# Expert layers as one stage with a region per expert, and spiking layers with counts in PSUM

## The diff under test

`stage_route` and `stage_experts` become one block, `stage_moe`. The shared expert is worked position by position (8 groups x 4 slices of hidden features), with the transposes of later tiles and the routing of earlier groups between; its up products use two banks, and counts of earlier picks run on from group to group (`before_me`), so that a group's rows can be scattered once it is routed. Each expert has a region of 4608 rows in DRAM for its tokens, blanked behind its last row, and a table gives each block its first row and expert. Normalising and x's second parts stay with VectorE there. In the spiking stage ScalarE normalises (with a shift from GpSimd) and copies each transposed tile to SBUF as well, VectorE makes the second parts of x once per group from there, the spike counts are held in PSUM, and the transposes and up products share two banks where there were four.

```diff
-def stage_route(...):                      # and stage_experts(...)
+def stage_moe(nc, core, stage, x1, x2, xn, route, router, first_up, first_dn, up_dram, dn_dram, NE, load=None):
+    PARTS = ((0, 4), (4, 8), (8, 16), (16, 24), (24, 32))
+    def tiles_at(pos):
+        g, f = pos // FT, pos % FT
+        if g < 2:
+            return range(TT + 8 * g + 2 * f, TT + 8 * g + 2 * f + 2)
+        t = TT + 16 + TT * (g - 2) + f
+        return range(t, t + 1) if t < T else range(0)
+    def group_at(half):
+        if 0 <= half < 4:
+            return half
+        return 4 + (half - 4) // 2 if half >= 4 and half % 2 == 0 and half < 2 * G - 4 else None
...
         @block.sync
+            sp.wait_ge(table_done, 1)
+            for e in range(E):
+                row = sp.value_load(blank_at[0:1, e:e + 1], min_val=0, max_val=E * REGION - N)
+                sp.dma_start(slots_x[bass.ds(row, N), :].rearrange("(p r) d -> p (r d)", p=P), blank[:, :]).then_inc(blanked, 16)
+            sp.wait_ge(table_done, 2)
+            sp.wait_ge(blanked, 16 * E)
             sp.wait_ge(scattered, 16 * 2 * T)
...
         @block.gpsimd
+            for g in range(G):
+                pool.wait_ge(slot_done, g + 1)
+                for t in range(g * TT, (g + 1) * TT):
+                    for k in range(2):
+                        at = bass.IndirectOffsetOnAxis(ap=slot_x[:, k, t:t + 1], axis=0)
+                        pool.indirect_dma_start(slots_x[:, :], at, xn[:, t, :], None).then_inc(scattered, 16)
...
         @block.tensor
+            def x_transposes(t):
+                pe.wait_ge(xn_ready, t + 1)
+                if t > 1:
+                    pe.wait_ge(x2_done, t - 1)
...
+            def routing(half):
+                ranked, seen = group_at(half - 2), group_at(half - 1)
...             # ranks of one group, turned logits of the next, logits of a third
-            for g in range(G):
-                ups(g, ...); downs(g, g == 0)
+            for pos in range(POS):
+                for t in tiles_at(pos):
+                    x_transposes(t)
+                if pos + 2 < POS:
+                    shared_up(pos + 2)
+                if pos % 2:
+                    routing(pos // 2)
+                shared_down(pos)
...
         @block.vector
+            for pos in range(POS):
+                if pos % FT == 0 and pos:
+                    add_shared(pos // FT - 1)
+                for t in tiles_at(pos):
+                    x_turned_rest(t)
+                if pos + 2 < POS:
+                    for t in tiles_at(pos + 2):
+                        normalise(t)
+                    split(pos + 2)
+                if pos in (1, 5):
+                    part(3 + pos // 5)
+                if pos % 2:
+                    routing(pos // 2)
+            add_shared(G - 1)
             turned_rest(0, 0)
+            shares()
...
 def stage_spikes(...):
-    HT, UT = 4, 3
+    HT, BANKS = 4, 2
+    BEFORE_REST = 7
-        y, mem, leak, spk = (s.sb(n, [P, TT, D]) for n in ("y", "mem", "leak", "spk"))
-        hp = [s.ps(f"hp{f}", [P, N]) for f in range(UT)]
-        trp = s.ps("trp", [P, N])
+        y, mem, leak = (s.sb(n, [P, TT, D]) for n in ("y", "mem", "leak"))
+        bank = [s.ps(f"bank{k}", [P, N]) for k in range(BANKS)]
+        spk = s.ps("spk", [P, TT, D])
...
+        def wait_free(pe, use):             # a bank is free once its last use was read
+            if place[use] >= BANKS:
+                kind, n = uses[place[use] - BANKS]
+                pe.wait_ge(relu_done if kind == "up" else xt_done, n + 1)
...
         @block.scalar
             def turned_out(t):
                 act.wait_ge(tr_done, t + 1)
+                new = turned(t).rearrange("p (c n) -> p c n", c=DC)
+                act.activation(x1[:, :, columns(t)], new, ACT.Copy).then_inc(x1_done, 1)
+                if t >= TT:
+                    act.wait_ge(x2_done, min(t // TT, G - 2) if t < T - TT // 2 else G - 2)
+                act.activation(xt[:, :, t % TT * P:(t % TT + 1) * P], new, ACT.Copy).then_inc(xt_done, 1)
+            def normalise(t):
+                if t < T:
+                    act.wait_ge(shift_done, t // TT + 1)
...
+                    act.activation(xn[:, t % TT, :], x[:, t, :], ACT.Identity, bias=shift[:, t:t + 1],
+                                   scale=rstd[:, t:t + 1]).then_inc(xn_ready, 1)
...
         @block.gpsimd
-                    pool.tensor_tensor(ln["rstd"][:, at], var[:, at], half_neg[:, :], ALU.pow).then_inc(rstd_done, 1)
+                    pool.tensor_tensor(rstd[:, at], var[:, at], half_neg[:, :], ALU.pow).then_inc(rstd_done, 1)
+                    pool.wait_ge(rstd_done, q + 1)
+                    pool.tensor_tensor(shift[:, at], less_mean[:, at], rstd[:, at], ALU.mult).then_inc(shift_done, 1)
...
         @block.vector
-            def rest(t):
+            def rest(g):
+                at, tiles = groups[g]
+                dve.wait_ge(xt_done, at + tiles)
...
+                dve.tensor_tensor(x2[:, :, cols], xt[:, :, own], x1[:, :, cols].bitcast(F32), ALU.subtract).then_inc(x2_done, 1)
...
             for g in range(1, G):
-                for k in range(TT):
-                    neuron_steps(g - 1, done, EARLY[k])
-                    ...
-                        rest(groups[g + 1][0] + k)
-                        normalise(groups[g + 1][0] + k + TT)
-                        arrive((g + 3) * TT + k)
-                neuron_steps(g - 1, done, L)
+                if (g + 2) * TT < T:
+                    part(g + 2)
+                neuron_steps(g - 1, 0, BEFORE_REST)
+                if g + 1 < G:
+                    rest(g + 1)
+                neuron_steps(g - 1, BEFORE_REST, L)
```

More of the change, by code:

```diff
@@ L45 @@
 BLOCKS = 23
+REGION = 4096 + BLOCK
+TAIL = BLOCKS - 4096 * 2 // BLOCK
+ROWS = 8 * REGION + TAIL * BLOCK
 CONSTANTS = ("ident", "cols", "iota")
[L49 to L94, removed]
 def dve_normalise(dve, out, x, ln, t):
@@ L360, in stage_experts @@
-def stage_experts(nc, core, stage, x1, x2, xn, route, first_up, first_dn, up_dram, dn_dram, NE, gather):
-    T, x = core["T"], core["x"]
     F = up_dram.shape[2] // DC
@@ L452, in _, with shared_up @@
         @block.tensor
         def _(pe):
+            def x_transposes(t):
+                pe.wait_ge(xn_ready, t + 1)
+                if t > 1:
+                    pe.wait_ge(x2_done, t - 1)
+                for c in range(DC):
+                    mm = pe.transpose(turned_tile(t)[:, c, :], xn[:, t, c * P:(c + 1) * P], core["ident"][:, :])
+                mm.then_inc(turned, 1)
+            def shared_up(n):
+                g, f = n // FT, n % FT
+                if f == 0:
+                    pe.wait_ge(x2_done, (g + 1) * TT)
+                if n == 0:
+                    pe.wait_ge(first_split, 1)
+                if n > 1:
+                    pe.wait_ge(act_done, n - 1)
+                at, k = group_columns(g), 0
+                for w, v in ((up1, x1), (up1, x2), (up2, x1)):
+                    for c in range(DC):
+                        mm = pe.matmul(hp[n % 2][:, :], w[:, c * F + f * P:c * F + (f + 1) * P], v[:, c, at],
+                                       start=(k == 0), stop=(k == 5))
+                        k += 1
+                mm.then_inc(hp_ready, 1)
@@ new lines, in shared_down @@
+            def shared_down(n):
+                g, f = n // FT, n % FT
+                if n == 0:
+                    pe.wait_ge(first_split, 2)
+                if f == 0 and g:
+                    pe.wait_ge(y_taken, g * 2)
+                pe.wait_ge(h_split, n + 1)
+                for t in range(TT):
+                    for k, (a, b) in enumerate(((h1, dn1), (h1, dn2), (h2, dn1))):
+                        mm = pe.matmul(yp[t // 2][:, t % 2, :], a[:, f, t * P:(t + 1) * P], b[:, f * D:(f + 1) * D],
+                                       start=(f == 0 and k == 0 and t % 2 == 0), stop=(f == FT - 1 and k == 2),
+                                       skip_group_check=True)
+                    if f == FT - 1 and t % 2:
+                        mm.then_inc(yp_ready, 1)
@@ new lines, in logits @@
+            def logits(g):
+                pe.wait_ge(x2_done, (g + 1) * TT)
+                pe.wait_ge(rw_split, 2)
+                if g:
+                    pe.wait_ge(lgT_done, g)
+                k = 0
+                for w, v in ((rw1, x1), (rw1, x2), (rw2, x1)):
+                    for c in range(DC):
+                        mm = pe.matmul(lgTp, w[:, c, :], v[:, c, group_columns(g)], start=(k == 0), stop=(k == 5))
+                        k += 1
+                mm.then_inc(router_done, 1)
@@ new lines, in routing @@
+            def routing(half):
+                ranked, seen = group_at(half - 2), group_at(half - 1)
+                if half in events:
+                    if events.index(half):
+                        pe.wait_ge(misc_read, events.index(half))
+                    if ranked is not None:
```

(153 more changed lines are left out.)

629 lines of the change are left out of this document (277 added, 352 removed).

## The program it belongs to

```python
def _L0_ffn_ref(x, router_w, router_b, w_up, w_down, shared_w_up, shared_w_down):
    logits = xt @ router_w.T + router_b
    probs = jax.nn.softmax(logits, axis=-1)
    top_vals, top_idx = jax.lax.top_k(probs, TOPK)          # TOPK = 2
    top_vals = top_vals / jnp.sum(top_vals, axis=-1, keepdims=True)
    combine = jnp.sum(jax.nn.one_hot(top_idx, E) * top_vals[..., None], axis=1)
    h = jnp.einsum('td,efd->tef', xt, w_up)
    y = jnp.einsum('tef,edf->ted', jax.nn.silu(h), w_down)
    out = jnp.einsum('ted,te->td', y, combine)
    hs = jnp.einsum('td,sfd->tsf', xt, shared_w_up)
    out = out + jnp.einsum('tsf,sdf->td', jax.nn.silu(hs), shared_w_down)

def _L1_ffn_ref(x, W_fc, W_proj):
    h = jnp.square(jax.nn.relu(jnp.einsum('bsd,fd->bsf', x, W_fc)))
    y = jnp.einsum('bsf,df->bsd', h, W_proj)
    def step(mem, _):
        reset = spike_fn(mem - 1.0)                          # 1 where above 0
        mem_new = 0.9 * mem + y - reset
        return (mem_new, spike_fn(mem_new - 1.0))
    _, spks = jax.lax.scan(step, jnp.zeros_like(y), None, length=5)
    return jnp.sum(spks, axis=0) / 5

x = x + 0.5 * L0_ffn(layernorm(x))       # stage 'moe'
x = x + L0_attn(layernorm(x))            # 'lin'
x = x + 0.5 * L0_ffn(layernorm(x))       # 'moe'
x = x + 0.5 * L1_ffn(layernorm(x))       # 'spike'
x = x + L1_attn(layernorm(x))            # 'soft'
x = x + 0.5 * L1_ffn(layernorm(x))       # 'spike'
```

## Baseline

| what | value |
|---|---|
| median of 3 | 3605.1 us |
| the profiled execution's own time | 3605.64 us |
| its span in the trace | 3603.6 us |
| mean granted clock of TensorE | 0.942 |
| busy: TensorE, VectorE, ScalarE, GpSimd | 3226.5, 2447.5, 2022.0, 1094.4 us |
| normalise (first expert layer) to first shared matmul | 27.4 to 79.5 us |
| first shared matmul to first matmul of a routed block | 79.5 to 175.1 us |
| last stores of blocks, second expert layer | 1280.1 us |
| first and last spike step, both spiking layers | 1357.5 and 3599.0 us |

### Its profile

How to read it: one execution, slowest core, us unless ns; L and a number is a source line. 1 busy time by engine, 2 the same in 40 slices (tenths; PEclk the granted TensorE clock), 3 DMA queues, 4 the chain that set the end, 5 groups by cost and what they waited for, 6 DMA issues and landing times. The chain is left out here.

```text
span 3603.6 us, 70800 instructions
## 1 busy us (share of the span) xinstructions
PE 3226.5 (90%) x25849; PEld 2115.9 (59%) x25849; DVE 2447.5 (68%) x3704; ACT 2022.0 (56%) x3991; POOL 1094.4 (30%) x1139
## 2 busy tenths in 40 slices
PE   4999969995999967875699999999999999999897
PEld 3899969994889856764233333333334333333786
DVE  6343456646343449883688888888788888883599
ACT  2355522222355534542177777777687777777564
POOL 1666543311756666532010101010101111010254
PEclk8999989996999979987599999999899999999998
DMA  5355420000255521014010101000000101000000
GB/s 204 117 173 176 152 61 28 25 4 13 94 176 173 174 86 33 15 69 152 20 32 3 31 6 28 11 24 15 16 24 12 28 8 31 2 2 5 24 18 30
DMA packets 122444, 206.71 MB, mean 57 GB/s; under 512 B 18544, under 2 KB 75888, under 8 KB 122096
## 3 DMA queue, kind: packets, MB, share of 16 engines
q1 hardware_dynamic: 109808, 168.53, 14.3%
q0 software_dynamic: 12288, 33.57, 2.9%
HBM read 127.58 MB, written 73.92 MB: 56 GB/s over the span
## 5 line engine op out<-in xcount | busy, mean ns | idle before, releaser
L2095 DVE TENSOR_REDUCE soft4h_top<-soft4h_ap 128x2 f32<-128x1024 f32 (+3 forms) x1152 | 1257.7, 1133 | 269.6 <-PE soft4h_ap L1916 180.8
L2053 ACT ACTIVATE soft4h_p<-soft4h_st 128x512 f32<-128x512 f32 (+3 forms) x2304 | 1175.3, 560 | 358.0 <-PE soft4h_st L1978 303.7
L1978 PE MATMUL soft4h_st<-soft4h_qs,soft4h_ks 50*128 50x512 f32 (+3 forms) x2304 | 787.6, 444 | 3.3 <-issue 3.3
L1916 PE MATMUL soft4h_ap<-soft4h_ks,soft4h_qs 48*128 48x512 f32 (+3 forms) x2304 | 711.7, 446 | 71.2 <-DMA soft4h_ks<-soft_qk_parts 41.6
L2002 PE MATMUL soft4h_op<-soft4h_p,soft4h_vh 128*17 128x256 f32 (+1 forms) x8704 | 713.9, 382 | 8.7 <-ACT soft4h_op_sb L2063 8.1
L1978 PEld LDWEIGHTS soft4h_st<-soft4h_qs,soft4h_ks 50*128 50x128 f32 x2304 | 338.0, 186 | 491.5 <-ACT soft4h_p L2053 392.3
L547 DVE TENSOR_TENSOR experts_h<-experts_h 128x512 fp32r<-128x512 f32 x248 | 211.7, 867 | 398.3 <-ACT experts_h L521 398.3
L1916 PEld LDWEIGHTS soft4h_ap<-soft4h_ks,soft4h_qs 48*128 48x128 f32 x2304 | 313.3, 190 | 143.6 <-DVE soft4h_top L2095 90.1
L468 PE MATMUL experts_yp<-moe_first,experts_h 128*128 128x256 f32 x1984 | 364.5, 282 | 0.0
L2002 PEld LDWEIGHTS soft4h_op<-soft4h_p,soft4h_vh 128*17 128x17 f32 x8704 | 151.5, 95 | 315.3 <-ACT soft4h_p L2053 152.2
L468 PEld LDWEIGHTS experts_yp<-moe_first,experts_h 128*128 128x128 f32 x1984 | 308.7, 188 | 0.7
(11 more groups left out here) (248 smaller groups left out, 5004.7 us busy)
## 6 DMA issues: line engine op xcount, KB each, us to landing
moe_raw<-in_up SPq DMA_DIRECT2D x48, 512.0 KB, 3.4
moe_raw<-in_dn SPq DMA_DIRECT2D x48, 512.0 KB, 6.1
experts_xr<-slots_x SPq DMA_DIRECT2D x46, 512.0 KB, 4.4
slots_y<-moe_xn SPq DMA_DIRECT2D x46, 512.0 KB
soft_qk_parts<-soft4p_parts SPq DMA_DIRECT2D x32, 512.0 KB, 2.9
soft4h_qs<-soft_qk_parts SPq DMA_DIRECT2D x384, 32.0 KB
slots_x<-route_blank SPq DMA_DIRECT2D x23, 512.0 KB, 14.9
soft4h_ks<-soft_qk_parts SPq DMA_DIRECT2D x128, 64.0 KB
```

The costliest lines, as they stand in the source:

```text
L1916: return pe.matmul(ap[slot][:, h, 0:width], qs[k][b:b + KA, t * P:(t + 1) * P], ks[k][b:b + KA, c * N:c * N + width], start=True, stop=c ! ...
L1978: pe.matmul(bank[h][:, lo:N], ks[k][b:b + KS, kt * P:(kt + 1) * P], qs[k][b:b + KS, g * N + lo:(g + 1) * N], start=True, stop=True).then_i ...
L2053: act.activation(p[i % P_RING][:, h, lo:N], st[(2 * i + h) % ST_RING][:, lo:N], ACT.Exp, scale=SCALE).then_inc(m["exp_done"], 1)
L2095: dve.reduce_max(top[g % 2][:, :, t % TG, c:c + 1], ap[slot][:, :, 0:width], AX_X).then_inc(m["a_free"], 1)
```

## Expected

TensorE, with routing and shared expert in series, was taken to bound the expert layers, VectorE the spiking layers. Savings of 37 + 32 (expert) and 32 + 14 (spiking) sum to 115 us: 3490 us, 3450 to 3545 in 8 of 10 cases.

## Timing with the edit

Run time stayed within half a per cent, down by 0.33%.

| | before | after |
|---|---|---|
| median | 3608.77 us (20 runs) | 3598.14 us (20 runs) |
| ratio to before | | 0.9967, 95% interval 0.9958 to 0.9977 |
| profiled execution, its span | 3605.64, 3603.6 us | 3596.98, 3595.1 us |
| mean granted clock | 0.942 | 0.943 |

What follows compares the result with a forecast made beforehand.

Steps and rivals of the forecast that it cites:

- the sum for the joined stage: First expert layer: 15 us start, 115 us of TensorE work, 8 us for VectorE; first block near 138 us, 37 us earlier.
- the routed blocks don't change: Both expert layers: the routed blocks themselves were claimed to stay as they were, with no saving.
- The rival named in the prediction: Expert and spiking layers: blocks start no earlier and spiking groups cost more, 3625 us; slower by over 0.2% given 0.05.
- Its first half: Expert layers: VectorE's in-order chain through routing and scatters starts the routed blocks no earlier.
- Its second half: Spiking layers: two banks in place of four, with ScalarE in every hand-over, cost each group 1 to 2 us.
- normalising leaves VectorE: Spiking layers: VectorE no longer normalises, saving 4 x 0.708 us a group.
- The count's term: Spiking layers: a count falls from 1.518 us to the 1.213 us of an operation reading PSUM, four a group.
- Second parts per group: Spiking layers: making x's second parts once per group saves VectorE about 0.5 us a group.
- the room that was forecast: Spiking layers: ScalarE takes over about 3 us a group, for which it has room.

## Afterwards

### Why the prediction was wrong

**The direction was right, the size a tenth of the forecast.** Forecast were 115 us and 3490 us; measured are 10.6 us and 3598.14 us, outside the range of 3450 to 3545 us. The forecast gave the expert layers 37 and 32 us, the spiking layers 32 and 14.

**The expert layers are the main cause.** The step that failed is the sum for the joined stage: about 115 us of TensorE's work behind a start of 15 us, with 8 us added for VectorE and nothing for any other wait, so that routed products start near 138 us. They start at 175.9 us, and the sum's terms measure 16.6 us for the start, 127.8 us for the work and 31.5 us in which TensorE stands still. So the largest error is the waits, 31.5 us against 8. The work was 13 us too small as well, and the trace before showed it: 115 was the sum of 30.5 us up to 69 us and about 85 us for the shared expert, but from 79.5 us, where the shared expert starts, to 175.1 us TensorE was busy 93.6 us, 126 us with what lies ahead of that.

In the second expert layer, of the 161 us that routing and shared expert took before, only 161 - 125.6 = 35 us were not TensorE's, and the forecast took 32 of them as saved. The joined stage has its own standstills: 8.7 us for the shared expert's down weights, 9.5 us for PSUM banks that VectorE frees behind its routing operations, and 13.4 us from the last shared product to the first routed one, where it had been 3 us, because blank stores and the rows' read come in turn behind a table that is ready only then. The layer's stretch grew from 160.7 to 174.3 us. In the first layer TensorE's first product came 19.1 us earlier (8.8 instead of 27.9 us), as it no longer waits for all of x, and this only made up for the same loss. With the new expert layers and the old spiking layers the kernel took 1.0072 of the time before (1.0046 to 1.0098). With the down weights split earlier, the finished group added to x ahead of the routing operations and no blank stores behind the table, all three in the changed kernel, it took 0.9842 (0.9821 to 0.9862) instead of 0.9967, some 45 us less: a good two fifths of the 104 us that went missing. The first routed product then comes at 154.9 us; of the 17 us still above the forecast, 11 are TensorE's work (125.6 us busy) and 5 its waits (12.8 us).

That the routed blocks don't change was off by little: they took 1.6 and 3.3 us more, and no run shows why.

**The rival named in the prediction** was that VectorE's in-order chain through routing and scatters starts the routed blocks no earlier, and that two PSUM banks in place of four cost each spiking group 1 to 2 us, for 3625 us. Its first half came out as said: 175.9 us against 175.1 before. But VectorE's chain was only part of the mechanism. Moving one operation of its list ahead of the routing gave 16 us, so there its order mattered, not its load (93 us busy in 149); the down weights wait for GpSimd's list and the rows for stores. After all three edits 10 us of waits for VectorE's second parts remain in each layer. Its second half isn't seen: the spiking layers gained.

**The spiking layers: right mechanism, terms too large.** The forecast was 4.5 us for each of eight groups, which is 36 us and not the 32 that were summed, from three terms: normalising leaves VectorE, counts read PSUM, second parts are made once per group. The first layer gave 19.0 us (2.4 a group). The last stretch gave 7.5 of 14: VectorE's busy time fell by 17.6 us there (224.5 to 206.9), but TensorE was already busy 281.0 of 325.3 us, and is 279.2 of 317.8 now. The term "normalising leaves VectorE, 4 x 0.708 us" counted stalls as work: the operation's median was 0.411 us and its longest 3.3 us. At the median the 32 of the first layer are 13.2 us of the 22.9, so 9.7 us were stalls. Operations that nobody touched grew by nearly as much: two small 128x4 additions from 164 to 598 and from 370 to 674 ns in the mean, the two adds of the gathered rows from 518 to 577 and from 700 to 732, 8.8 us in all. So it looks as if the stalls moved to what VectorE does now at those moments; no run tried it. The count's term, 1.518 to 1.213 us, came out as 1.404 to 1.229 us in the first layer. Second parts per group saved nothing instead of 0.5 us a group: 13.2 us before and 13.4 after. ScalarE had the room that was forecast (busy 158.9 of 284 us), and TensorE waits only 0.9 us in this layer for the copies of ScalarE that free the two banks. With the new spiking layers and the old expert layers the kernel took 0.9956 (0.9937 to 0.9975).

**Left open**: two stages that nothing touches differ between the profiled runs. Linear attention took 361.2 to 369.8 us, the softmax stage 1686.8 to 1701.6 us. In the softmax stage the runs part in the 50 us that begin 200 us behind its start. The kernel before, then the one with the new expert layers alone (stretch in us; busy us and instructions of TensorE, its weight loads, VectorE, ScalarE and GpSimd; granted clock; DMA share and GB/s):

```profile
1788.00:1838.00 50.00, 48.99 (x439) 19.05 (x441) 42.30 (x46) 35.42 (x74) 8.29 (x18) 0.96 0.11 31
...
1812.00:1862.00 50.00, 49.73 (x337) 18.32 (x329) 32.12 (x36) 26.89 (x56) 4.86 (x13) 0.64 0.10 23
```

The four runs with a granted clock of 0.64 to 0.69 there have a stage of 1695.2 to 1701.6 us, the four with 0.92 to 0.99 one of 1686.8 to 1690.2 us. In the 100 us ahead of it all eight look alike: a clock of 0.50, and TensorE busy for 42 to 44 us. Why each run gets its clock wasn't tried, and it blurs the two halves' sum: the medians are -16 and +26 us alone, -11 together. Both runs with one half alone have the long stage, 9.8 and 11.4 us above the kernel before; without it their traces give -21.7 and +23.5 us, and the two halves together -5.1.

### What to carry to other kernels

Before joining a serial stage with a dense one, subtract the dense engine's own busy time over the whole of both from their length: the rest is all that overlap can save, and every wait of the joined stage is paid from it. Follow each hand-over once through the in-order lists (what stands ahead of a weight split, of the operation that frees a bank, of the transfer that the next stage starts with); here two reorderings and the place of the blank stores decided some 45 us. And price an operation that leaves an engine by its median, not its mean, where the mean holds stalls: here 8.8 of 9.7 us seem to have stayed behind.

### What the hardware showed that was not expected

VectorE's normalising of two tiles took 3.52 us, where two take 0.73 us, exactly while GpSimd cast and subtracted weights. Statistics of four tiles, begun at 9.65 us and beside another such cast from 9.97 us on, took 1.40 us, and none of these in the whole trace took over 0.43 us. The timeline of the kernel after:

```profile
28.05 1.04 POOL L240 CAST moes_first<-moes_raw 128x1024 fp32r<-128x1024 f32 x1
28.14 3.52 DVE L54 TENSOR_SCALAR moes_xn<-core_x,moe_ln_mean,moe_ln_rstd 128x256 f32<-128x256 f32 x2 [1.09 <-POOL moe_ln_rstd L235]
29.17 2.34 POOL L242 TENSOR_TENSOR moes_second<-moes_raw,moes_first 128x1024 fp32r<-128x1024 f32 x1
```

The Trainium skill, "SBUF — State Buffer", section "Who interferes with whom", says that such a `tensor_scalar` can take the port pair that VectorE shares with GpSimd, and that whoever comes second blocks for the whole instruction; the trace agrees, as VectorE is done at 31.66 us, just after GpSimd at 31.51 us. The same section of the Trainium skill says that an operation of VectorE with two SBUF inputs contends with GpSimd's reads, and that one with at most one, outside the modes that use both ports, doesn't. The spiking layers agree: the count, now with one input in PSUM, went from a mean of 1404 to 1229 ns, while the operation that resets the neuron, still with both in SBUF, has 1530 ns.

TensorE's clock can take back part of what an earlier start gives: with the down weights split early it was granted 0.71 in 60 to 75 us, although it had been busy 27.90 of the 30 us before at a clock of 0.96, and a lead of 6.8 us at about 40 us shrank to 1.8 us at the first routed product (3.6 us of this by the clock, as an estimate from the products of that window). It needn't happen: with all three waits taken out, the down weights split early too, the clock was 1.00 in the same 15 us.
